# Longer runs of filler products in TensorE's order, in the first half of a graph layer kernel

### What is the reference?

```python
def _L0_gnn_ref(input, adj, adj_scaling_factor, weight, wgt_alpha, act_alpha, act_alpha2):
    mean = jnp.mean(weight)
    std = jnp.std(weight, ddof=1)
    weight_q = _weight_quant((weight - mean) / std, wgt_alpha, 3)
    x = _act_quant(input, act_alpha, 4)
    support = jnp.matmul(x / act_delta, weight_q / wgt_delta) * act_delta * wgt_delta
    support_q = _act_quant(jax.nn.relu(support), act_alpha2, 4)
    output = jnp.matmul(adj / adj_scaling_factor, support_q / support_delta)
    return output * adj_scaling_factor * support_delta

h = jnp.maximum(_layernorm(x, axis=-1), 0.0)
x = x + _L0_gnn_ref(h, adj, ...)
h = jnp.maximum(_layernorm(x, axis=-1), 0.0)
x = x + _L1_gnn_ref(h, adj, ...)     # attention over pairs that adj allows
```

### Which lines change?

Six of the seven `keep_awake` counts grow: 8 to 15, 2 to 4, 3 to 6, 2 to 7, 1 to 3 and 6 to 21. That is 34 more products, 62 instead of 28. The order of everything else is the same.

```diff
         spread_scalars()
         keep_awake(pe, 6)
         w_sum_all()
-        keep_awake(pe, 8)
+        keep_awake(pe, 15)
         transposes(0)
-        keep_awake(pe, 2)
+        keep_awake(pe, 4)
         transposes(1)
-        keep_awake(pe, 3)
+        keep_awake(pe, 6)
         products(0)
         products(1)
         bases(0)
         transposes(2)
-        keep_awake(pe, 2)
+        keep_awake(pe, 7)
         products(2)
         transposes(3)
-        keep_awake(pe, 1)
+        keep_awake(pe, 3)
         indices(0)
-        keep_awake(pe, 6)
+        keep_awake(pe, 21)
         bases(1)
         products(3)
         sums(0, 3, hi)
```

### What did one profiled run look like?

One profiled execution on the slowest core, in us unless ns is written; L12 is line 12 of the kernel. 1 busy time (PEld: TensorE's weight loads), 2 busy tenths in 40 slices (PEclk: granted clock), 3 DMA queues, 4 the chain that ended last, 5 costly groups with the idle time before them and its releaser, 6 DMA issues. The chain is left out here.

```text
span 67.4 us, 1045 instructions; the slowest of 8 cores (65.3 to 67.4 us)
## 1 busy us (share of the span) xinstructions
PE 41.5 (62%) x254; PEld 20.1 (30%) x254; DVE 50.6 (75%) x147; ACT 36.3 (54%) x98; POOL 39.9 (59%) x65
## 2 busy tenths in 40 slices
PE   0380006706899755399999994999799939920000
PEld 0340005303633343233362551553355322400000
DVE  0010594999678999699359996998999999999900
ACT  1700000189896999952009885999589641461100
POOL 5899760038875371888918873499898950076000
PEclk9999999999999999555599999999999999999965
DMA  0798999999899830087941689500000000004380
GB/s 0 177 180 236 260 323 411 365 318 369 322 372 279 290 136 10 11 250 224 281 182 33 204 219 306 171 0 0 0 10 0 0 0 0 5 15 156 156 295 26
DMA packets 2523, 11.11 MB, mean 165 GB/s; under 512 B 338, under 2 KB 338, under 8 KB 2130
## 3 DMA queue, kind: packets, MB, share of 16 engines
q1 hardware_dynamic: 1872, 7.87, 36.2%
q0 software_dynamic: 640, 3.15, 15.9%
q10 hardware_dynamic: 2, 0.00, 0.0%
HBM read 9.96 MB, written 1.05 MB: 163 GB/s over the span
## 5 line engine op out<-in xcount | busy, mean ns | idle before, releaser
L351 PE MATMUL psum<-wq,xqT 128*128 128x512 f16 x48 | 13.6, 422 | 0.6 <-ACT xqT L509 0.6
L966 POOL DMA_INDIRECT late_in<-nodes,index x8 | 8.8, 1094 | 4.9 <-DVE index L773 3.3
L971 POOL TENSOR_SCALAR support<-sr 128x512 f16<-128x512 uint16 x6 | 9.8, 1629 | 2.3 <-ACT sr L516 1.8
L366 PE MATMUL psum<-support,hi 128*128 128x512 f16 x32 | 10.8, 444 | 0.4 <-DVE support L658 0.3
L509 ACT ACTIVATE xqT<-psum,byte_top 128x512 f16<-128x512 f16 x12 | 8.2, 683 | 2.6 <-PE psum L341 2.5
L366 PE MATMUL psum<-support,lo 128*128 128x512 f16 x32 | 9.0, 380 | 0.2 <-DVE lo L662 0.2
L516 ACT ACTIVATE sr<-psum,sc 128x512 uint16<-128x512 f32 x12 | 8.1, 679 | 1.6 <-PE psum L351 1.6
L341 PE MATMUL psum<-ident,zq 128*128 128x128 f16 x48 | 5.1, 234 | 4.2 <-POOL zq L956 3.1
L956 POOL TENSOR_SCALAR zq<-late_in,x_lin 128x512 uint8<-128x512 f32 x6 | 5.3, 882 | 2.8 <-DVE x_lin L652 2.8
L532 ACT ACTIVATE x_sd<-x_mv,sc 128x1 f32<-128x1 f32 (+1 forms) x10 | 3.6, 381 | 5.8 <-DVE x_mv L642 5.8
L351 PEld LDWEIGHTS psum<-wq,xqT 128*128 128x128 f16 x48 | 4.8, 106 | 6.0 <-ACT xqT L509 1.0
(11 more groups left out here) (100 smaller groups left out, 81.7 us busy)
## 6 DMA issues: line engine op xcount, KB each, us to landing
scan<-adj_scan SPq DMA_DIRECT2D x2, 1024.0 KB, 14.4
scan<-adj_scan SPq DMA_DIRECT2D x2, 768.0 KB, 16.2
w_sb<-weight SPq DMA_DIRECT2D x2, 512.0 KB, 7.2
x_in<-own_x SPq DMA_DIRECT2D x2, 512.0 KB, 10.2
adj_in<-own_adj SPq DMA_DIRECT2D x1, 1024.0 KB, 20.1
out<-res SPq DMA_DIRECT2D x4, 256.0 KB, 2.4
late_in<-nodes,index POOLq DMA_INDIRECT x8, 5.0
par_row<-scalars ACTq DMA_DIRECT2D x1, 0.0 KB
```

Source lines behind the costliest of these rows:

```text
L351: mm = pe.matmul(psum[:, I_BANK + i % 2, :], xqT[:, i % TURNED, c, :], wq[:, c, :], start=(c == 0), stop=(c == FT - 1))
L366: mm = pe.matmul(psum[:, g, :], part_of(part, i)[:, at:at + P], support[:, i, :], start=g not in begun, stop=(left[g] == 0))
L966: pool.indirect_dma_start(late_in[:, k, :], None, nodes[k // FILLED][:, :], bass.IndirectOffsetOnAxis(ap=index[:, k:k + 1], axis=0)).then_ ...
L971: pool.tensor_scalar(support[:, i, :], sr[:, i % ROUNDED, :], ACT_LEVELS, None, ALU.min).then_inc(support_ready[i], 1)
```

### What were the times without the change?

| | before |
|---|---|
| time, median of 3 | 69.03 us (68.96 to 69.3) |
| the profiled execution | 69.19 us |
| its slowest core's span | 67.4 us (the cores: 65.3 to 67.4) |
| TensorE busy | 41.5 us, 62% |
| VectorE busy | 50.6 us, 75% |
| ScalarE busy | 36.3 us, 54% |
| GpSimd busy | 39.9 us, 59% |
| mean granted clock, core 5 | 0.927 |
| filler products | 28, busy 6.3 us |

### What did the forecast say?

The prediction took the kernel to be bound, where the change acts, by VectorE's chain of indices and once by TensorE. 69.03 - 1.44 + 0.3 gave 67.9 us, with a range of 67.1 to 69.1 us.

### Did it help?

The kernel now needs 1.0% less time.

| | before | changed |
|---|---|---|
| time, median of 20 runs each | 69.31 us (68.52 to 70.14) | 68.66 us (67.69 to 69.61) |
| the profiled execution | 69.19 us | 68.62 us |
| spans of its cores | 65.3 to 67.4 us | 64.9 to 66.9 us |
| mean granted clock of the cores | 0.900 to 0.947 | 0.937 to 0.979 |

The ratio is 0.990, with a 95% interval of 0.9858 to 0.9943: 1.0% faster, where 1.6% was forecast (67.9 against the 69.03 us known then; against 69.31 us it would be 2.0%). Some executions are disturbed on part of their cores and take longer, so the ratios here compare the undisturbed ones alone, while the medians are of all, and of two later profiles (the changed kernel once more, and the later index) four cores each are read.

The account below looks back on a forecast made before the run.

Parts of the forecast that it names:

- the fillers fit: Behind the first index products: fifteen more fillers need 1.6 us, the wait there is 1.90 us, so they delay nothing.
- the clock is held: On TensorE ahead of the second index products: products(3) and the eight sums save about 0.9 and 1.8 us.
- The outcome feared: Clock falls while the 21 fillers run from 25.33 us; products(3) starts 1.6 us late, 70.6 us; chance of slower 0.09.
- the term of 1.44 us: At GpSimd's gather 4, late by its wait for the second index: an earlier index gains at most 1.44 us.
- 0.3 us of loss in later waits: Behind gather 4: some of the gain is lost in later waits, 0.3 us added back to the time.
- neither gain nor loss: Three more fillers before products(0) could cost 0.3 to 0.6 us, eight products shrink by up to 1.0 us; counted as equal.

### Why was the prediction right in its mechanism and too large in its size?

**The main cause.** The other cores' nodes are found in two halves. For the second, VectorE makes a table, TensorE's second index products read it, and GpSimd then issues gather 4, the first of the last four gathers. With the fillers behind the first index products TensorE keeps its full clock through products(3) and the eight sums that stand ahead of the second index products. These four and eight products take 1.02 and 1.89 us in place of 1.87 and 3.62 on core 5, VectorE has its second index 1.8 us sooner there, and gather 4 starts on average 0.54 us sooner behind the table that it rests on (2.66 us against 3.20 over eight cores).

That gather 4's start is what counts is shown in two ways. With the second index moved back in VectorE's order, clock and fillers untouched, gather 4 came 1.2 us later (3.87 us behind the table), the first row sum, with which the last part begins, came at 22.16 us, and the kernel took 70.45 us against 68.72 us, 2.1% over the kernel before. That is more than the change undone, as gather 4 came at 3.20 us on average before. But three cores of the kernel before (0, 5 and 7) had gather 4 at 3.82 us, and their first row sum came at 22.01 us; the changed kernel has it at 20.95 us on the same three. On the five others it was 20.62 and is 20.77 us. So the gain is that of the three cores whose gather 4 was late.

**Right: the fillers fit.** The prediction gave the last group 1.6 us more in a wait of 1.90 us. Its 21 fillers took 2.47 us and the wait left is 0.26 us. The products behind that wait start 0.10 us behind VectorE's count on every core of both kernels, and the first transposes 0.06 us behind the rows they read. Nor did any other group hold the index chain up: from VectorE's ranking of the first half's nodes (the first place) to the second nodes table it takes 10.08 us in both.

**Right: the clock is held and both groups of products speed up.** For core 5, 0.9 and 1.8 us were forecast for products(3) and the eight sums, and 0.85 and 1.73 us measured. The granted clock was 0.50 behind a stretch with 1.61 us of TensorE work in 3 us, and 1.00 behind one with 2.91 us. The Trainium skill, TensorE: Matmul & The Clock Gate, section "What's actually happening", has a gate at half rate that recent activity opens. The trace agrees with it. The outcome feared, that the clock would fall all the same and the fillers run at 0.21 us each, for 70.6 us, did not occur in the changed kernel's first profile on any core from 26 to 36 us. In its second profile the clock fell on one core, from 33 us, behind the second index products.

**Wrong: the slowest core's wait was taken for every core's.** This is the step that failed: the term of 1.44 us for gather 4's wait for the index, which came from core 5. Of these 0.27 us stand ahead of every gather and can't go, so 1.17 us were to be had there. Only cores 0, 5 and 7 had that much, those on which the half clock lasted through all eight sums (3.62 us each; 2.47 to 3.22 us on the others). The other five had 0.5 us or less, and two of them nothing, since GpSimd was itself busy until then with the rounding of tile 3 (bound_support(3)). The mean is 0.54 us. The time is the slowest core's, and with core 5 relieved, cores 0 and 6, whose first transposes started latest, end last (66.8 and 66.9 us).

**Wrong: what is gained at gather 4 doesn't all reach the end.** The prediction allowed 0.3 us of loss in later waits. On core 5 gather 4 gained 1.17 us and the first row sum only 0.44 us (21.55 against 21.99 us behind the table), as VectorE then waited 2.1 us for gathered rows; over eight cores 0.54 us became 0.30. The gathers' transfers are the next limit: with bound_support(3) moved from GpSimd to VectorE, gather 4 came another 0.37 us and the last gather 0.9 us sooner, but the last rows landed no sooner (17.5 against 17.3 us behind the start of gather 0), and the first row sum came at 20.88 us, against 20.84.

**Missed: the early half counts a little.** The fillers ahead of products(0) were booked as neither gain nor loss. The stretch from the first transposes to the first place fell by 0.34 us (6.10 to 5.76); other kernels with and without these fillers put it nearer 0.2 us, within their scatter.

**The slow clock has a second place where it can cost.** With the index products moved up and no filler added, gather 4 was as early as in the changed kernel, yet the kernel was 1.4% slower than before. The clock stayed at half on five cores until 35 or 36 us, ScalarE waited 3.25 us on one of them for the transposes of the first gathered tile, behind the sums, and VectorE then 2.94 us. In the kernel before this cost isn't seen: those transposes came 0.6 to 0.7 us later than in the changed kernel on the five cores whose gather 4 was hardly late, and the first row sum didn't. The prediction left it out, and nothing here shows that it should have been in.

The sum as measured, mean over cores: 0.34 us early and 0.30 us behind the second table, 0.64 of the 0.65 us from the first transposes to the last instruction. How far the time itself follows stays open. The first comparison gave 0.990 (0.9858 to 0.9943), the same two kernels on another chip 0.9973 (0.9906 to 1.0040); with only the three later counts raised the ratio was 1.0025 and with only the three earlier ones 1.0028, both with intervals that hold a gain of half a per cent, and a loss as well. Also open is what spreads the landings. Over all profiles that record it, gather 3 took 5.0 to 6.5 us (median 5.4) where gather 4 started 8.5 us or more behind gather 0, and 4.8 to 8.5 us (median 6.4) where it started within 7.9 us.

### What carries over to other kernels?

Before a wait of the slowest core goes into the sum, read the same wait on every core, and subtract what the waiting engine would have been busy with anyway: here 1.44 us became 0.54. Where the freed work is an issue of transfers, look at whether the transfers ahead of it have landed; here issues made sooner than the changed kernel's landed no sooner. The fillers cost nothing here because each group ended inside a wait, and they paid in the stretch ahead of the products that others wait for.

### What did the runs show of the hardware?

- In the kernel before, TensorE's granted clock fell to 0.50 on all eight cores with no idle time over 1.90 us between the first transposes and the fall. On core 5 a stretch with 1.61 us of work in 3 us came before it. With 2.91 us of work it stayed at 1.00.
- When the fall comes differs from core to core in one execution: products(3) took 1.87 us on core 5 and 1.02 us on core 2 before, in the same order of the same instructions.
- The last of eight indirect gathers landed 17.5 us behind the first one's start with the fifth issued 7.0 us behind it, and 17.3 us with 7.4 us (means of eight cores). Before, it was 17.9 us on the three cores with the fifth at 8.6 us and 17.0 us on the other five; with the later index, the fifth again at 8.6 us, 18.5 us on four cores.
